# A cross-attention written out by hand: every engine goes through the heads in pairs instead of one by one

## Chip, cores, metric

One NeuronCore of a Trainium2 chip. The metric is the device time of one execution in microseconds (us).

## What is computed

x is 16 sequences of 112 tokens of 256 features, ctx a context of 375 tokens for each. Four layers with residual sums follow each other; the change touches the first.

```python
q, k, v = layernorm(x) @ Wq, ctx @ Wk, ctx @ Wv      # 16 heads of 64
attn = softmax(q @ k.T / 8)                          # per sequence and head: 112 x 375
x = x + (attn @ v) @ Wo + bo
x = x + moe_ffn(layernorm(x))                        # shared expert and the better of two, 256 -> 1024 -> 256
x = x + softmax(mask(layernorm(x) @ ctx.T / 16)) @ ctx
x = x + int8_ffn(layernorm(x))
```

## The kernel before, in words

Each engine has an instruction stream of its own, written by hand, and semaphores order them. The attention (function `batch` of each engine) goes by sequences b; each has two halves c = 0, 1 of eight heads (u = 2b + c counts halves, HH = 8, g = 8u + s counts heads). Batches 1 to 14 are a loop; the first and the last are written apart. A half has eight steps s = 0 to 7, and in each step an engine takes one head and, beside it, one unit of the projections for the next half:

- TensorE, step s: scores of head g (L1236: two matmuls of 128 rows, since the high part and the rest of K stand stacked in k_stack, and the high part and the rest of Q in q_parts), into bank 2 or 3 by turns; then unit s of the next half (L1205: s = 0 is Q, 1 to 4 are K, 5 to 7 are V; it writes bank s % 2); at s = 4 the output projection of the half before (L1276, project_out); at s = 6 turn_tokens (L1198); at even s the V products of the pair that lies four heads back (L1255, mix_pair: 12 matmuls of 64 columns); last, turn_probs of head g-2 (L1248: three transposes into bank 4 or 5). Scores of head g wait until the exponential of g-2 has emptied their bank.
- ScalarE, step s: the high part ("hi") of unit s-1 out of its bank (L528: two halves of 64 partitions for Q and K, one copy for V), tokens_out or heads_out, the exponential of head g with its sum (L582), and at odd s probs_out (L553), the copy of the odd head's transposes out of bank 5.
- VectorE, step s: reciprocal of the sum of head g-1 (L805), the negated maximum of head g (L850), unit_lo of unit s-1 (L786: the rest of Q or K, which frees the bank; V units have none), x_update, normalise, heads_rest (L815), three steps of the next norm (norm2_steps: in c = 1, s = 0 to 4), and at even s probs_out (L809), the copy of the even head's transposes out of bank 4.
- GpSimd: probabilities times reciprocal (L473), head by head. SyncE: loads, and double_q (L383), which copies Q to the other 64 partitions.

A unit k waits until the bank of unit k-2 has been emptied: line 1207, with the semaphore proj_used, which comes from unit_lo for Q and K and from ScalarE for V. V products wait for both copies of their pair (line 1268, probs_t_ready). The order of the instructions inside a step is the order of each engine's queue.

Beside this, the first batch splits weights: piece_hi and piece_lo of an FFN weight (s = 4 and 5 of both halves), wo_hi and wo_lo (c = 1, s = 6 and 7; L592 and L870). In the last half (u = 31) there are no units; there TensorE also takes gate_difference, VectorE split_shared and choose_experts.

Of the kernel before, what the change touches and what calls it, by code (L numbers as in the profile page):

```python
# [15 lines left out]
F32 = mybir.dt.float32  # L16
# [30 lines left out]
def build_program(nc, x, ctx_t, ctx_n, row_mask, wq, wk, wv, wo, bo, gate, ffn_up, ffn_b1, ffn_down, ffn_b2,  # L47
# [10 lines left out]
    HH = H // 2  # L58
# [13 lines left out]
    with ExitStack() as ctx:  # L72
# [242 lines left out]
        def unit_count(f, k):  # L315

            return 4 * f + k // 2 + 1
# [194 lines left out]
        def _(eng):  # L512
# [46 lines left out]
            def round_ctx(b):  # L559

                eng.wait_ge(ctx_loaded, 16 * (b + 1))
                eng.activation(ctx_hi[:, :, :], ctx_raw[:, :, :], ACT.Copy).then_inc(ctx_rounded, 1)

            def batch(b, first=False, last=False):
                for c, u, project, _ in halves(b, last):
                    for s in range(HH):
                        g = HH * u + s
                        r = (HH * c + s) % 4
                        if project and c == 1 and s == 0:
                            eng.wait_ge(proj_ready[1], unit_count(u, 7))  # L570
                            round_ctx(b + 1)
                        leaving = split_unit(first, project, u, c, s)
                        if leaving:
                            unit(*leaving)
                        if s == NORM_STEP + 1 and c == 0 and not last:
                            tokens_out(0, b + 1, heads_bank[1])
                        if s == NORM_STEP + 1 and c == 1 and not first:
                            tokens_out(1, b - 1, heads_bank[0])
                        if s == 3 and not (first and c == 0):
                            heads_out(u - 1, 1 - c)  # L580
                        eng.wait_ge(max_ready, g + 1)
                        eng.activation(probs[r][:, :], bank[2 + s % 2][0:S, 0:C], ACT.Exp,  # L582
                                       bias=neg_max[:, r:r + 1], accum_out=row_sum[:, r:r + 1]) \
                           .then_inc(exp_ready, 1)
# [137 lines left out]
        def _(eng):  # L722
# [82 lines left out]
            def rcp(g, r):  # L805
                eng.wait_ge(exp_ready, g + 1)
                eng.reciprocal(row_rcp[:, r:r + 1], row_sum[:, r:r + 1]).then_inc(rcp_ready, 1)  # L807

            def probs_out(g):  # L809

# [28 lines left out]

            def batch(b, first=False, last=False):  # L840
                for c, u, project, bf in halves(b, last):
                    for s in range(HH):
                        g = HH * u + s
                        n = HH * c + s
# [12 lines left out]
                        if s == WO_STEP + 1 and not (first and c == 0):  # L857
                            eng.wait_ge(bo_added, b if c == 0 else b + 1)
                            x_update(b - 1 if c == 0 else b, u - 1, 1 - c)
# [4 lines left out]
                        if s == 3 and not first:  # L864
                            heads_rest(u - 1, 1 - c)
                        if first and s == WO_STEP + 1:
                            piece_lo(FFN_PIECE + c)
                        if first and c == 1 and s == WO_STEP + 3:
                            eng.wait_ge(wo_rounded, 1)
                            eng.tensor_tensor(wo_lo[:, :, :], wo_sb[:, :, :], wo_hi[:, :, :].bitcast(F32),  # L870
                                              ALU.subtract).then_inc(wo_split, 1)
                        if not first:
# [5 lines left out]
                        if s % 2 == 0 and not (first and n < 2):  # L878
# [61 lines left out]
            rcp(G - 1, 3)  # L940
            probs_out(G - 2)

            heads_rest(2 * B - 1, 1)
# [253 lines left out]
        def _(eng):  # L1197
# [35 lines left out]
                            n += 1  # L1233
                m.then_inc(proj_ready[k % 2], 1)

            def scores(g, u, c, s):  # L1236
                if s == 0:
                    eng.wait_ge(q_doubled, 32 * (u + 1))
                if s % 2 == 0:
                    eng.wait_ge(proj_used[(K_UNIT + s // 2) % 2], unit_count(u, K_UNIT + s // 2))  # L1240
                if positive(g - 1):
                    eng.wait_ge(exp_ready, g - 1)
                for n in range(2):
                    m = eng.matmul(bank[2 + s % 2][0:S, 0:CP], q_parts[c][:, s % 2, n, s // 2, :],  # L1244
                                   k_stack[c][:, s, :], start=(n == 0), stop=(n == 1))
                m.then_inc(scores_ready, 1)

            def turn_probs(g, r):  # L1248
                eng.wait_ge(probs_ready, g + 1)
# [53 lines left out]

            def batch(b, first=False, last=False):
                for c, u, project, bf in halves(b, last):
                    for s in range(HH):
                        g, n = HH * u + s, HH * c + s
                        scores(g, u, c, s)
                        if last and c == 1 and s == 2:
                            eng.wait_ge(gate_step, 4)  # L1310
                            eng.wait_ge(proj_used[1], unit_count(u, 7))
                            gate_difference(0)
                        if project:
                            if first and c == 0 and s == 0:
                                eng.wait_ge(wq_loaded[1], 16)
                            if first and c == 0 and s == K_UNIT:
                                eng.wait_ge(weights_split, 3)
                            if first and c == 0 and s == V_UNIT:
                                eng.wait_ge(weights_split, 4)
                            unit(u + 1, s, 1 - c, bf)  # L1320
                        if s == WO_STEP and not (first and c == 0):
                            project_out(u - 1, 1 - c)
                        if s == NORM_STEP and positive(u):
                            eng.wait_ge(x_added, u)
                        if s == NORM_STEP and c == 0 and not last:
                            turn_tokens(0, b + 1, heads_bank[1])
                        if s == NORM_STEP and c == 1 and not first:
                            turn_tokens(1, b - 1, heads_bank[0])
                        if s % 2 == 0 and not (first and n < 4):
                            back = s < 4  # L1330


                            turned = (B if last else b + 2) if c == 1 else b - 1
# [241 lines left out]
```

## Time and profile before

| | us |
|---|---|
| runs (median of three; lowest to highest) | 1075.41 (1071.13 to 1078.08) |
| the profiled execution | 1072.01 |
| its span in the trace | 1070.2 |
| TensorE busy in the span | 994.7 (93%) |
| VectorE, ScalarE, GpSimd busy | 720.6, 571.1, 239.4 |

The trace is of the execution that took 1072.01; the 1.8 us beside its span lie ahead of and behind it. Matmuls are pipelined: in the rows of TensorE a matmul's duration holds its fill and drain, so that the distance of two starts tells what it costs, not the duration.

### The profile page before, as it was taken

Reading aid. Unit: us, or ns where it says so; the run is one execution under the profiler, and the core shown is the slowest. Engines: PE = TensorE matmul, PEld = TensorE weight load, DVE = VectorE, ACT = ScalarE, POOL = GpSimd, SP = SyncE. Lnnn points to the kernel's source line nnn. Section 1 sums busy time; section 2 is a strip of 40 time slices with the busy share of each in tenths; the row PEclk is TensorE's granted clock in tenths of the full one; section 3 lists DMA queues with packets and bytes.
Section 4 is the critical chain, followed back from the end, with each engine's and each line's share of the span. In section 5 each row is a group of like instructions: output and inputs, shape, how many; then the busy total and the mean of one; then the engine's idle time right before and its main releaser. Section 6 shows DMA issues by size and latency. Waiting matters only on the chain.

```text
span 1070.2 us, 20005 instructions
## 1 busy us (share of the span) xinstructions
PE 994.7 (93%) x6620; PEld 856.2 (80%) x6620; DVE 720.6 (67%) x1894; ACT 571.1 (53%) x1358; POOL 239.4 (22%) x296
## 2 busy tenths in 40 slices
PE   5899999999999999999999999998999999999853
PEld 4778888888888888888888888877998898898733
DVE  6887666676666766777567676776765565664467
ACT  4676666666666566666666666654323323334223
POOL 0232332333323323332333233331000000000114
PEclk9999999999999999999999999999999999999985
DMA  9221010110101101111011010002420300301202
GB/s 279 93 49 46 18 32 17 49 32 17 32 17 49 32 17 32 30 36 32 17 32 45 20 32 17 21 15 81 127 75 15 87 14 16 99 1 46 70 1 69
DMA packets 25198, 48.32 MB, mean 45 GB/s; under 512 B 2640, under 2 KB 17520, under 8 KB 24160
## 3 DMA queue, kind: packets, MB, share of 16 engines
q1 hardware_dynamic: 25168, 47.93, 15.8%
q8 instruction: 17, 0.28, 0.1%
q14 instruction: 13, 0.11, 0.0%
HBM read 31.41 MB, written 1.84 MB: 31 GB/s over the span
## 4 chain that ended last, share of the span: by engine, by line
PE 73%; DVE 18%; issue 5%; DMA 1%; ACT 1%; DVEq 0%; SPq 0%; POOL 0%; ACTq 0%
PE bank L1232 17%; PE bank L1379 11%; PE bank L1445 11%; PE bank L1271 7%; PE bank L1251 7%; PE bank L1214 5%; DVE k_stack L801 5%; PE bank L1292 4%; PE bank L1244 4%; DVE q_parts L793 4%; DVE neg_max L850 2%; PE bank L1408 2%; PE bank L1428 2%; DMA q_parts<-q_parts 1%; DVE row_rcp L807 1%
## 5 line engine op out<-in xcount | busy, mean ns | idle before, releaser
L473 POOL TENSOR_TENSOR probs<-probs,row_rcp 112x375 f32<-112x375 f32 x256 | 208.2, 813 | 494.2 <-DVE row_rcp L807 494.2
L582 ACT ACTIVATE probs<-bank,neg_max 112x375 f32<-112x375 f32 x256 | 146.8, 573 | 227.7 <-DVE neg_max L850 227.2
L812 DVE COPY probs_t<-bank 125x336 f32<-125x336 f32 x128 | 64.9, 507 | 152.0 <-PE bank L1251 151.4
L850 DVE TENSOR_REDUCE neg_max<-bank 112x1 f32<-112x375 f32 x256 | 136.9, 535 | 18.0 <-PE bank L1244 16.9
L1244 PE MATMUL bank<-k_stack,q_parts 128*112 128x376 f32 x512 | 147.8, 370 | 1.2 <-DMA q_parts<-q_parts 1.2
L662 ACT ACTIVATE hid<-bank,b_col 128x448 f32<-128x448 f32 x96 | 60.9, 634 | 160.4 <-PE bank L1445 158.1
L801 DVE TENSOR_TENSOR k_stack<-bank,k_stack 64x376 fp32r<-64x376 f32 x256 | 140.1, 547 | 7.4 <-ACT k_stack L540 1.2
L1251 PE MATMUL bank<-ident,probs 112*125 112x112 f32 x768 | 135.2, 285 | 0.0
L1251 PEld LDWEIGHTS bank<-ident,probs 112*125 112x125 f32 x768 | 112.4, 187 | 24.1
L540 ACT ACTIVATE k_stack<-bank 64x376 fp32r<-64x376 f32 x256 | 121.0, 473 | 4.0 <-PE bank L1232 2.4
L1232 PE MATMUL bank<-ctx_hi,wk_hi 128*128 128x376 f32 x256 | 92.3, 360 | 26.4 <-DVE k_stack L801 16.8
L1018 DVE CAST hid_hi<-hid 128x448 fp32r<-128x448 f32 x96 | 37.7, 392 | 100.1 <-ACT hid L662 99.2
L1271 PE MATMUL bank<-probs_t,v 125*64 125x112 f32 x1536 | 101.8, 267 | 2.5 <-ACT probs_t L556 2.5
L1271 PEld LDWEIGHTS bank<-probs_t,v 125*64 125x64 f32 x1536 | 74.5, 136 | 24.2 <-issue 11.7
L1232 PEld LDWEIGHTS bank<-ctx_hi,wk_hi 128*128 128x128 f32 x256 | 48.0, 187 | 48.1 <-DVE k_stack L801 27.6
L1232 PE MATMUL bank<-ctx_hi,wk_lo 128*128 128x376 f32 x256 | 85.2, 333 | 0.0
L1232 PE MATMUL bank<-ctx_lo,wk_hi 128*128 128x376 f32 x256 | 85.0, 332 | 0.0
L1232 PE MATMUL bank<-wv_hi,ctx_hi 128*125 128x512 f32 x192 | 79.0, 411 | 1.6 <-DVE k_stack L801 1.6
L487 POOL TENSOR_TENSOR x_biased<-x_all,qb_row 112x512 f32<-112x512 f32 x8 | 10.7, 1367 | 291.9 <-PE bank L1379 284.9
L1379 PE MATMUL bank<-hid_hi,down_hi 128*128 128x448 f32 x192 | 75.8, 395 | 0.0
L1232 PE MATMUL bank<-wv_hi,ctx_lo 128*125 128x512 f32 x192 | 75.8, 395 | 0.0
L1232 PE MATMUL bank<-wv_lo,ctx_hi 128*125 128x512 f32 x192 | 75.7, 394 | 0.0
(150 smaller groups left out, 2029.4 us busy)
## 6 DMA issues: line engine op xcount, KB each, us to landing
q_parts<-q_parts SPq DMA_DIRECT2D x64, 224.0 KB, 3.3
ctx_raw<-in_ctx_t SPq DMA_DIRECT2D x16, 375.0 KB, 4.1
stage<-in_ffn_up SPq DMA_DIRECT2D x3, 1024.0 KB, 4.9
stage<-in_ffn_down SPq DMA_DIRECT2D x3, 1024.0 KB, 7.0
stage<-in_ctx_t SPq DMA_DIRECT2D x8, 375.0 KB, 5.1
stage<-in_ctx_n SPq DMA_DIRECT2D x8, 375.0 KB
ring_more<-in_ctx_t SPq DMA_DIRECT2D x8, 375.0 KB, 6.4
ring_more<-in_ctx_n SPq DMA_DIRECT2D x8, 375.0 KB
```

Source lines behind the costliest of these rows:

```text
L473: eng.tensor_tensor(probs[r][:, :], probs[r][:, :], row_rcp[:, r:r + 1].broadcast_to([S, C]), ALU.mult).then_inc(probs_ready, 1)
L540: o = eng.activation(k_stack[cf][rows, 2 * (k - K_UNIT) + e, :], bank[k % 2][rows, 0:CP], ACT.Copy)
L582: eng.activation(probs[r][:, :], bank[2 + s % 2][0:S, 0:C], ACT.Exp, bias=neg_max[:, r:r + 1], accum_out=row_sum[:, r:r + 1]) \
L801: o = eng.tensor_tensor(k_stack[cf][there, h, :], bank[k % 2][here, 0:CP], k_stack[cf][here, h, :].bitcast(F32), ALU.subtract)
L812: eng.tensor_copy(probs_t[0][:, :, :], bank[4][0:CJ, 0:JT * S].rearrange("p (j s) -> p j s", j=JT)) \
L850: eng.tensor_reduce(neg_max[:, n % 4:n % 4 + 1], bank[2 + s % 2][0:S, 0:C], AX.X, ALU.max, negate=True).then_inc(max_ready, 1)
L1232: m = eng.matmul(dest, wp, ap, start=(n == 0), stop=(n == 3 * KT - 1))
L1244: m = eng.matmul(bank[2 + s % 2][0:S, 0:CP], q_parts[c][:, s % 2, n, s // 2, :], k_stack[c][:, s, :], start=(n == 0), stop=(n == 1))
L1251: t = eng.transpose(bank[4 + r % 2][0:CJ, j * S:(j + 1) * S], probs[r][:, j * CJ:(j + 1) * CJ], ident[0:S, 0:S])
L1271: m = eng.matmul(heads_bank[c][DH * e:DH * e + DH, (s // 2) * S:(s // 2 + 1) * S], v_sb[c][:, j, (s + e) * DH:(s + e + 1) * DH], probs_t[e ...
L1379: mm = eng.matmul(bank[3 + k][:, 0:GT], wp, ap, start=(n == 0 and i == 0), stop=(n == STAGES - 1 and i == 2))
L1445: mm = eng.matmul(bank[n % 3][:, 0:GT], wp, ap, start=(i == 0), stop=(i == 3 * KT - 1))
```

## The change

Every stream but GpSimd's and SyncE's goes by pairs of steps, s = 0, 2, 4, 6. What each instruction computes, its buffers and its counts stay.

- TensorE: scores of heads g and g+1 in a row (waiting for the exponentials of both heads of the pair before), V products of the pair four heads back, unit s, project_out at s = 4, transposes of heads g-2 and g-1, unit s+1, turn_tokens at s = 6.
- ScalarE: hi of unit s-1, both exponentials, heads_out at s = 2, hi of unit s, probs_out of head g-1, and behind them tokens_out (s = 6) and the pieces of the first batch.
- VectorE: both maxima, unit_lo of s-1, ctx_rest, normalise, steps of the norm, one reciprocal for two heads, unit_lo of s, x_update, probs_out of head g-2, heads_rest, the pieces, steps of the norm of s+1.

```diff
@@ ScalarE
-                    for s in range(HH):
-                        g = HH * u + s
-                        r = (HH * c + s) % 4
+                    for s in range(0, HH, 2):
+                        g, n = HH * u + s, HH * c + s
...
                         leaving = split_unit(first, project, u, c, s)
                         if leaving:
                             unit(*leaving)
+                        exponentials(g, n % 4)
+                        exponentials(g + 1, n % 4 + 1)
+                        if s == 2 and not (first and c == 0):
+                            heads_out(u - 1, 1 - c)
+                        leaving = split_unit(first, project, u, c, s + 1)
+                        if leaving:
+                            unit(*leaving)
+                        if not (first and n < 2):
+                            probs_out(g - 1)
...
-                        eng.wait_ge(max_ready, g + 1)
-                        eng.activation(probs[r][:, :], bank[2 + s % 2][0:S, 0:C], ACT.Exp,
...
-                        if s % 2 == 1 and not (first and c == 0 and s < 2):
-                            probs_out(g - 2)
@@ VectorE
+            def pair_rcp(g, r):
+                eng.wait_ge(exp_ready, g + 2)
+                eng.reciprocal(row_rcp[:, r:r + 2], row_sum[:, r:r + 2]).then_inc(rcp_ready, 2)
...
-                        if not (first and n < 1):
-                            rcp(g - 1, (n - 1) % 4)
                         eng.wait_ge(scores_ready, g + 1)
-                        eng.tensor_reduce(neg_max[:, n % 4:n % 4 + 1], bank[2 + s % 2][0:S, 0:C], AX.X, ALU.max,
-                                          negate=True).then_inc(max_ready, 1)
+                        largest_score(n % 4)
+                        eng.wait_ge(scores_ready, g + 2)
+                        largest_score(n % 4 + 1)
                         leaving = split_unit(first, project, u, c, s)
                         if leaving and leaving[1] < V_UNIT:
                             unit_lo(*leaving)
...
                         if first:
                             norm1_steps(n)
+                        else:
                             norm2_steps(b - 1, c, s)
...
+                        pair_rcp(g, n % 4)
+                        leaving = split_unit(first, project, u, c, s + 1)
+                        if leaving and leaving[1] < V_UNIT:
+                            unit_lo(*leaving)
+                        if s == WO_STEP and not (first and c == 0):
+                            eng.wait_ge(bo_added, b if c == 0 else b + 1)
+                            x_update(b - 1 if c == 0 else b, u - 1, 1 - c)
+                        if not first:
+                            norm2_waits(b - 1, c, s + 1)
+                        if not (first and n < 2):
                             probs_out(g - 2)
+                        if s == 2 and not first:
+                            heads_rest(u - 1, 1 - c)
...
+                            norm2_steps(b - 1, c, s + 1)
@@ TensorE
+            def pair_scores(g, u, c, s):
...
+                eng.wait_ge(proj_used[(K_UNIT + s // 2) % 2], unit_count(u, K_UNIT + s // 2))
+                if positive(g):
+                    eng.wait_ge(exp_ready, g)
+                for e in range(2):
+                    for n in range(2):
+                        m = eng.matmul(bank[2 + e][0:S, 0:CP], q_parts[c][:, e, n, s // 2, :],
+                                       k_stack[c][:, s + e, :], start=(n == 0), stop=(n == 1))
+                    m.then_inc(scores_ready, 1)
...
-                    for s in range(HH):
+                    for s in range(0, HH, 2):
                         g, n = HH * u + s, HH * c + s
-                        scores(g, u, c, s)
+                        pair_scores(g, u, c, s)
+                        if not (first and n < 4):
+                            back = s < 4
...
+                            mix_pair(u - 1 if back else u, (1 - c) if back else c, (s - 4) % HH, turned)
...
                             unit(u + 1, s, 1 - c, bf)
                         if s == WO_STEP and not (first and c == 0):
                             project_out(u - 1, 1 - c)
+                        if not (first and n < 2):
+                            turn_probs(g - 2, (n - 2) % 4)
+                            turn_probs(g - 1, (n - 1) % 4)
+                        if project:
...
+                            unit(u + 1, s + 1, 1 - c, bf)
...
-                        if s % 2 == 0 and not (first and n < 4):
-                            back = s < 4
...
-                            mix_pair(u - 1 if back else u, (1 - c) if back else c, (s - 4) % HH, turned)
-                        if not (first and n < 2):
-                            turn_probs(g - 2, (n - 2) % 4)
```

## Rows read from the trace of the kernel before

**Rows 1.** The page: busy time by engine, granted clock in 40 slices, chain by engine.
```profile
PE 994.7 (93%) x6620; PEld 856.2 (80%) x6620; DVE 720.6 (67%) x1894; ACT 571.1 (53%) x1358; POOL 239.4 (22%) x296
...
PEclk9999999999999999999999999999999999999985
...
PE 73%; DVE 18%; issue 5%; DMA 1%; ACT 1%; DVEq 0%; SPq 0%; POOL 0%; ACTq 0%
```

**Rows 2.** Windows: attention in mid-run; a half with c = 1; one with c = 0.
```profile
80.00:730.00 650.00, 624.88 (x4715) 536.61 (x4715) 447.01 (x1218) 407.14 (x1041) 203.35 (x252) 1.00 0.11 28
...
402.46:424.56 22.10, 21.29 (x163) 18.33 (x162) 16.06 (x48) 14.17 (x36) 7.20 (x9) 1.00 0.15 38
424.56:446.41 21.85, 21.25 (x163) 18.32 (x162) 14.19 (x36) 13.67 (x35) 6.51 (x8) 1.00 0.08 21
```
(The columns are the length, busy us and count of PE, PEld, DVE, ACT, POOL, then granted clock, DMA share and GB/s.)

**Rows 3.** Groups by line, engine and shape: busy us, mean ns of one, idle before.
```profile
L473 POOL TENSOR_TENSOR probs<-probs,row_rcp 112x375 f32<-112x375 f32 x256 | 208.2, 813 | 494.2 <-DVE row_rcp L807 494.2
L582 ACT ACTIVATE probs<-bank,neg_max 112x375 f32<-112x375 f32 x256 | 146.8, 573 | 227.7 <-DVE neg_max L850 227.2
L801 DVE TENSOR_TENSOR k_stack<-bank,k_stack 64x376 fp32r<-64x376 f32 x256 | 140.1, 547 | 7.4 <-ACT k_stack L540 1.2
L850 DVE TENSOR_REDUCE neg_max<-bank 112x1 f32<-112x375 f32 x256 | 136.9, 535 | 18.0 <-PE bank L1244 16.9
...
L540 ACT ACTIVATE k_stack<-bank 64x376 fp32r<-64x376 f32 x256 | 121.0, 473 | 4.0 <-PE bank L1232 2.4
...
L812 DVE COPY probs_t<-bank 125x336 f32<-125x336 f32 x128 | 64.9, 507 | 152.0 <-PE bank L1251 151.4
...
L793 DVE SCALAR_TENSOR_TENSOR q_parts<-bank,q_parts 64x448 fp32r<-64x448 f32 x64 | 39.5, 617 | 0.7 <-ACT q_parts L535 0.2
...
L535 ACT ACTIVATE q_parts<-bank 64x448 fp32r<-64x448 f32 x64 | 34.4, 537 | 10.3 <-PE bank L1214 10.0
```

**Rows 4.** Timeline of TensorE, half with c = 1: start us, us, what, wait before.
```profile
402.87 1.93 PE L1214 MATMUL bank<-xn_t,wq_sb 128*128 x16
404.74 0.80 PE L1271 MATMUL bank<-probs_t,v 125*64 125x112 f32 x12
405.46 0.58 PE L1251 MATMUL bank<-ident,probs 112*125 112x112 f32 x3
405.81 0.58 PE L1244 MATMUL bank<-k_stack,q_parts 128*112 128x376 f32 x2
406.22 0.34 PE L1232 MATMUL bank<-ctx_hi,wk_hi 128*128 128x376 f32 x1
...
407.25 0.48 PE L1251 MATMUL bank<-ident,probs 112*125 112x112 f32 x3
407.49 0.59 PE L1244 MATMUL bank<-k_stack,q_parts 128*112 128x376 f32 x2
408.32 0.44 PE L1232 MATMUL bank<-ctx_hi,wk_hi 128*128 128x376 f32 x1 [0.24 <-DVE q_parts L793]
408.60 0.33 PE L1232 MATMUL bank<-ctx_lo,wk_hi 128*128 128x376 f32 x1
...
412.30 0.58 PE L1244 MATMUL bank<-k_stack,q_parts 128*112 128x376 f32 x2
413.45 0.44 PE L1232 MATMUL bank<-ctx_hi,wk_hi 128*128 128x376 f32 x1 [0.58 <-DVE k_stack L801]
```

**Rows 5.** Waits over the run: us in total, times, longest us.
```profile
PEld bank L1232 <- DVE k_stack L801: 35.7, 65, 1.4
...
PEld bank L1232 <- DVE q_parts L793: 20.3, 32, 2.0
```

**Rows 6.** Timeline of VectorE at the end of the first batch.
```profile
72.47 2.29 DVE L870 TENSOR_TENSOR wo_lo<-wo_sb,wo_hi 128x2048 fp32r<-128x2048 f32 x1 [1.19 <-ACT wo_hi L592]
```

**Rows 7.** Timeline of TensorE, the last half: first scores, a wait, the FFN's first matmul.
```profile
710.18 0.57 PE L1244 MATMUL bank<-k_stack,q_parts 128*112 128x376 f32 x2
...
718.78 0.38 PE L1292 MATMUL bank<-wo_hi,heads_hi 128*112 128x256 f32 x1 [1.68 <-DVE heads_lo L818]
...
730.48 0.47 PE L1445 MATMUL bank<-xs_hi,up_hi 128*128 128x448 f32 x1
```

More of the change, by code:

```diff
@@ L574, in batch @@
                             unit(*leaving)
-                        if s == NORM_STEP + 1 and c == 0 and not last:
+                        exponentials(g, n % 4)
[7 more added lines that the diff above has]
+                            probs_out(g - 1)
+                        if s == NORM_STEP and c == 0 and not last:
                             tokens_out(0, b + 1, heads_bank[1])
-                        if s == NORM_STEP + 1 and c == 1 and not first:
+                        if s == NORM_STEP and c == 1 and not first:
                             tokens_out(1, b - 1, heads_bank[0])
-                        if s == 3 and not (first and c == 0):
-                            heads_out(u - 1, 1 - c)
-                        eng.wait_ge(max_ready, g + 1)
-                        eng.activation(probs[r][:, :], bank[2 + s % 2][0:S, 0:C], ACT.Exp,
-                                       bias=neg_max[:, r:r + 1], accum_out=row_sum[:, r:r + 1]) \
-                           .then_inc(exp_ready, 1)
-                        if s % 2 == 1 and not (first and c == 0 and s < 2):
-                            probs_out(g - 2)
                         if first and s == WO_STEP:
@@ L803, in unit_lo, with largest_score @@
                     o.then_inc(proj_used[k % 2], 1)
-            def rcp(g, r):
-                eng.wait_ge(exp_ready, g + 1)
-                eng.reciprocal(row_rcp[:, r:r + 1], row_sum[:, r:r + 1]).then_inc(rcp_ready, 1)
+            def largest_score(r):
+                eng.tensor_reduce(neg_max[:, r:r + 1], bank[2 + r % 2][0:S, 0:C], AX.X, ALU.max, negate=True) \
+                   .then_inc(max_ready, 1)
+            def pair_rcp(g, r):
+                eng.wait_ge(exp_ready, g + 2)
+                eng.reciprocal(row_rcp[:, r:r + 2], row_sum[:, r:r + 2]).then_inc(rcp_ready, 2)
             def probs_out(g):
@@ L856, in batch @@
                             ctx_rest(b + 1)
-                        if s == WO_STEP + 1 and not (first and c == 0):
-                            eng.wait_ge(bo_added, b if c == 0 else b + 1)
-                            x_update(b - 1 if c == 0 else b, u - 1, 1 - c)
                         if s == WO_STEP and c == 0 and not last:
@@ L863, in batch @@
                             norm1_steps(n)
[L864 to L872, printed above, removed]
+                        else:
                             norm2_steps(b - 1, c, s)
@@ L877, in batch @@
                             choose_experts(0)
-                        if s % 2 == 0 and not (first and n < 2):
-                            probs_out(g - 2)
+                        pair_rcp(g, n % 4)
[8 more added lines that the diff above has]
+                        if not (first and n < 2):
+                            probs_out(g - 2)
+                        if s == 2 and not first:
+                            heads_rest(u - 1, 1 - c)
+                        if first and s == WO_STEP:
+                            piece_lo(FFN_PIECE + c)
+                        if first and c == 1 and s == WO_STEP + 2:
+                            eng.wait_ge(wo_rounded, 1)
+                            eng.tensor_tensor(wo_lo[:, :, :], wo_sb[:, :, :], wo_hi[:, :, :].bitcast(F32),
+                                              ALU.subtract).then_inc(wo_split, 1)
+                        if first:
+                            norm1_steps(n + 1)
+                        else:
+                            norm2_steps(b - 1, c, s + 1)
             def norm2_waits(b, c, s):
@@ L939, in _ @@
             G = B * H
-            rcp(G - 1, 3)
             probs_out(G - 2)
@@ L1234, in unit @@
                 m.then_inc(proj_ready[k % 2], 1)
-            def scores(g, u, c, s):
+            def pair_scores(g, u, c, s):
                 if s == 0:
                     eng.wait_ge(q_doubled, 32 * (u + 1))
[L1239 to L1246, printed above, removed]
+                eng.wait_ge(proj_used[(K_UNIT + s // 2) % 2], unit_count(u, K_UNIT + s // 2))
[6 more added lines that the diff above has]
+                    m.then_inc(scores_ready, 1)
             def turn_probs(g, r):
@@ L1305, in batch @@
                 for c, u, project, bf in halves(b, last):
-                    for s in range(HH):
+                    for s in range(0, HH, 2):
                         g, n = HH * u + s, HH * c + s
-                        scores(g, u, c, s)
+                        pair_scores(g, u, c, s)
+                        if not (first and n < 4):
+                            back = s < 4
+                            turned = (B if last else b + 2) if c == 1 else b - 1
+                            mix_pair(u - 1 if back else u, (1 - c) if back else c, (s - 4) % HH, turned)
                         if last and c == 1 and s == 2:
@@ L1315, in batch @@
                                 eng.wait_ge(wq_loaded[1], 16)
[L1316 to L1319, printed above, removed]
                             unit(u + 1, s, 1 - c, bf)
@@ L1322, in batch @@
                             project_out(u - 1, 1 - c)
+                        if not (first and n < 2):
+                            turn_probs(g - 2, (n - 2) % 4)
+                            turn_probs(g - 1, (n - 1) % 4)
+                        if project:
+                            if first and c == 0 and s + 1 == K_UNIT:
+                                eng.wait_ge(weights_split, 3)
+                            if first and c == 0 and s + 1 == V_UNIT:
+                                eng.wait_ge(weights_split, 4)
+                            unit(u + 1, s + 1, 1 - c, bf)
                         if s == NORM_STEP and positive(u):
```

8 lines of the change are left out of this document (5 added, 3 removed).

## The prediction, as put on record before the changed kernel ran

> **What bounds the kernel now.** I read the page's shares first: TensorE is busy 93% of the span and carries 73% of the chain that ended last, at a granted clock of nine tenths or more (1.00, its 2.4 GHz level, in the attention's stretch) [rows 1, 2]. So the question is what happens to TensorE's own work and to the gaps in it. The change touches the attention only, 31 projecting halves of about 22 us and a last one without projections. The windows of two halves in mid-run give 22.10 us for a half with c = 1 and 21.85 us for one with c = 0 [rows 2]. The timeline of TensorE then splits a half. Unhindered, scores of a head take 0.41 (405.81 to 406.22), a Q unit 1.86, a K unit 1.03, three transposes 0.24 behind a unit and 0.35 behind V products, V products 0.72 [rows 4]. Two places are longer: the K unit of step 2 starts 0.83 behind its scores instead of 0.41, that of step 4 (c = 1) 1.15 behind, and in each the first matmul takes 0.28 instead of 0.17 (a K unit's 1.03 over its six). That is 0.53 and 0.85 us lost, with 0.1 in step 6 some 1.5 in this half; for c = 0, whose step 4 by the difference of the windows loses 0.2 less, 1.3. The waits say the same: TensorE's weight loads waited 35.7 us in 65 waits for k_stack's rest (L801) and 20.3 us in 32 for q_parts' (L793), 56 us over some 32 halves, 1.75 each with the part that older matmuls cover [rows 5]. Without its gaps a half is 20.6 us of TensorE work.
>
> **TensorE's work after the change.** Every matmul stays. Per pair the order becomes four score matmuls (4 x 0.17 and about 0.1 into the V products: 0.77), V products 0.73, unit s, six transposes (0.56 from 0.24 and 0.35), unit s+1. The V products keep one entry and one exit per pair; behind them now comes a unit, which pays the 0.1 that the transposes paid (0.35 against 0.24 [rows 4]). So a K unit behind V is 1.13, one behind transposes 1.10. K pair: 0.77 + 0.73 + 1.13 + 0.56 + 1.10 = 4.29, against 2 x 0.41 + 2 x 1.03 + 0.72 + 0.09 + 0.35 + 0.24 = 4.28 before. No gain; bounds for a half are -0.1 (no cost between score matmuls) and +0.2 (four units each paying 0.05 more). I take +0.1.
>
> **The waits that go.** Unit k needs the bank of unit k-2, emptied by ScalarE (hi) and VectorE (rest). Between them TensorE now has a whole pair's scores and V products, or scores, V products, a unit and transposes. So the losses of 1.5 and 1.3 nearly vanish. If nothing came instead, 31 halves x 1.4 = 43 us would be gained.
>
> **The wait that comes: V products.** Pair s multiplies the probabilities that pair s-2 turned, and does it right behind its scores; before, a unit lay ahead of it. VectorE's copy of the even head out of bank 4 (L812) stands behind unit_lo(s) in its queue. Behind the copy wait the V products, and behind these unit s and all TensorE work; ScalarE's hi of unit s stands behind both exponentials and heads_out. Laid out with durations of [rows 3] and 0.04 us from engine to engine, from the pair's scores at 0:
> Pair 0: Q starts at 0.77 + 0.73 = 1.50, its last result is there at 1.50 + 1.93 + 0.1 = 3.53 [rows 4]. ScalarE's two (2 x 0.54) end at 4.65, VectorE's two (2 x 0.62) at 5.93, the copy (0.51) at 6.48, V can start at 6.52. TensorE itself is ready at 1.50 + 1.90 + 0.56 + 1.10 + 0.77 = 5.83. Wait: 0.7.
> Pair 2, c = 0: K unit starts at X, result X + 1.29, ScalarE (2 x 0.47) X + 2.29, VectorE (2 x 0.55) X + 3.44, copy X + 4.03; TensorE ready at X + 1.13 + 0.56 + 1.10 + 0.77 = X + 3.56. Wait: 0.5.
> Pair 2, c = 1: VectorE runs three steps of the norm (0.46 together) ahead of the maxima. The first maximum starts 6.83, the second ends 7.83, its exponential 8.52; heads_out (0.54) to 9.06, hi of K to 10.03, rest 11.18, copy 11.72, so V at 11.77. TensorE, whose second K unit waited 0.14 for the rest of the one before, is ready at 10.94. Wait: 0.8.
> Pairs 4 and 6: TensorE has the output projection and V units of 1.39 to 1.46 each there, the copy is 0.4 us early. GpSimd's two products (0.81 each [rows 3]) follow a reciprocal at about 3.0 and end at 4.8, over 3 us before their transposes in the next pair: no wait.
> Sum: c = 1 waits 0.7 + 0.14 + 0.8 = 1.7 against 1.5, c = 0 1.2 against 1.3. With +0.1 of work +0.3 and 0.0, mean +0.15 per half, 29 halves: +4.4 us. The trace of before shows V products waiting for a copy hardly at all, so the new wait is bounded: below by 0, above by the longest wait that any unit has now (2.0 us less what is hidden, about 1.3 per place). I take the layout, since its durations are all measured; the ends go into the range.
>
> The Trainium skill (TensorE: Matmul & The Clock Gate, Part 1, engine queue depth) has VectorE and ScalarE as strict first-in-first-out and TensorE as able to pull weight loads, but not matmuls, ahead. If matmuls too could pass a waiting one, the sum would lack the V waits and be about 1.3 us per half shorter; the trace speaks for the rule, as scores and transposes behind a waiting K unit never start before it [rows 4].
>
> **Ends of the stretch.** The first batch: wo_hi and wo_lo (VectorE's 2.29 us from 72.47 [rows 6]) move behind probs_out, at the end of pair 6 with c = 1, and the next pair's maxima stand behind wo_lo. By the same layout their exponentials come some 4 us late and the next V products 2.7 us, against about 1.1 us that this costs now: +2 (0 to +4). The last half takes 20.30 us (710.18 to 730.48 [rows 7]) of which TensorE waited about 5: heads_lo alone 1.68. By pairs the rest of the heads is ready sooner, and laid out in the same way (pairs starting at 0, 2.4, 6.0, 10.4, last V products to 17.0) it takes 17: -3 (-5 to 0).
> Sum: +4.4 + 2 - 3 = +3.4 us on the profiled execution's own 1072.0, thus 1075.4, +0.3%. That execution lies 0.3% below the median of 1075.4, so the forecast is 1079 us on the median's scale.
>
> **Rivals.**
> (a) Faster: the V wait is hidden. If K and Q rests and the copy finish 0.5 us sooner than laid out (each link of hi, rest and copy beginning 0.1 to 0.2 before the end of the one ahead, as back-to-back operations of one engine do), waits of a half fall from 1.45 to about 0.6: 30 x -0.85 + 3 = -22, 1054 us. For it: the rests are the only thing that TensorE waits for now [rows 5]. Against: Q's chain of pair 0 has no slack in it, each link is a measured duration.
> (b) Slower: lateness adds up. VectorE's work of a c = 1 K pair is 2 x 0.53 + 2 x 1.11 + 0.15 + 0.51 + 0.62 + 6 x 0.19 = 5.6 us against TensorE's 4.29. If the maxima of the next pair come late enough that its exponentials, which both stand before hi of unit s, hold up hi in every K pair and not in c = 1's alone, each V wait grows by some 0.5 us: 30 x (0.15 + 1.0) - 1 = +34, 1109; by half of that, 1092. It decides from the point where the second exponential ends later than the result of unit s, in c = 0 at 8.16 against 8.52 in my layout, 0.4 us of slack.
> (c) It does not do what it says: scores of a pair wait for both exponentials of the pair before. They end 2.3 us into a pair of 4.3, at worst 3.5 with norm steps, so no wait; if half the pairs waited 0.3 us: 128 x 0.15 = +19, 1098.
>
> **Chances.** Forecast, no change that can be told: 0.53. (a) and lesser forms of it: 0.17. (b) 0.22, (c) 0.08. About 1% is what a measurement of this kernel can tell from no change. Range 1060 to 1100: from a V wait about 0.6 us per half shorter than laid out (the nearer part of (a)) to (c), with the half of (b) inside; the likeliest case alone is 1069 to 1088, from the bounds of the work (-0.2 and +0.1 on my +0.1, -6 to +3) and of the two ends (-4 to +5).
>
> **What would show it.** After the change: L1232's waits for k_stack and q_parts below 15 us together; in their place waits of L1271 for probs_t L812, 0.5 to 0.8 us, two per half, some 40 us; a c = 1 half of 22.3 to 22.4 and a c = 0 half of 21.8 to 21.9; TensorE's busy time within 5 us of 994.7; the last half near 17. Wrong, if L1271 waits under 20 us (then (a)), if L1244 waits for the exponentials (then (c)), or if V waits are over 1.2 each (then (b)).

## The result and the profile after

The changed kernel took 1082.72 us (median of 13 runs, 1080.62 to 1086.08) against 1075.45 us before (13 runs, 1071.13 to 1079.31): ratio 1.0067, 95% interval 1.005 to 1.0084. So +7.3 us (+5.4 to +9.0 by the interval), where +3.6 was forecast: a small loss that the runs do tell from none. The experiments below ran in two later series, with the kernel before beside them (medians 1076.37 and 1075.32 us) and without the changed kernel; where a text below says that a run is so many us under the changed kernel, that is against 1082.72. The page of the changed kernel, busy time, clock and chain, which answer to [rows 1]:

```profile
PE 990.7 (91%) x6620; PEld 860.9 (79%) x6620; DVE 712.5 (66%) x1766; ACT 577.4 (53%) x1358; POOL 233.3 (22%) x296
...
PEclk9998999999999999999999999999999999999985
...
PE 73%; DVE 11%; ACT 8%; issue 6%; DMA 2%; DVEq 0%; ACTq 0%; SPq 0%; POOL 0%
```

TensorE's busy time barely moved (990.7 us against 994.7), the time went into its gaps. ScalarE and VectorE now take turns on the chain (8% and 11%, before 1% and 18%). The waits of the changed kernel (us, times, longest; TensorE and its weight loads), against [rows 5]:

```profile
PE bank L1290 <- DVE probs_t L823: 35.8, 50, 1.9
...
PE bank L1263 <- DMA q_parts<-q_parts: 4.7, 1, 4.7
PE bank L1290 <- issue: 5.3, 13, 0.4
...
PE bank L1250 <- DVE k_stack L807: 2.7, 3, 1.1
...
PEld bank L1250 <- DVE k_stack L807: 6.3, 19, 1.4
PEld bank L1250 <- DVE q_parts L799: 2.9, 2, 1.8
```

(PE: matmuls. PEld: weight loads, which wait beside them.) The units' waits for the rests (now L807 and L799) are gone, but for a few at the start and 0.2 us in each half with c = 1, and the V products (L1290) wait instead. Where they do is in the timeline of TensorE; first a half with c = 1, then the two pairs that wait in one with c = 0:

```profile
415.34 0.91 PE L1263 MATMUL bank<-k_stack,q_parts 128*112 128x376 f32 x4
416.18 0.80 PE L1290 MATMUL bank<-probs_t,v 125*64 125x112 f32 x12
416.91 2.04 PE L1232 MATMUL bank<-xn_t,wq_sb 128*128 x16
...
420.49 0.85 PE L1263 MATMUL bank<-k_stack,q_parts 128*112 128x376 f32 x4
421.96 0.80 PE L1290 MATMUL bank<-probs_t,v 125*64 125x112 f32 x12 [0.62 <-DVE probs_t L823]
...
427.43 0.80 PE L1290 MATMUL bank<-probs_t,v 125*64 125x112 f32 x12 [0.83 <-DVE probs_t L823]
...
398.59 0.85 PE L1263 MATMUL bank<-k_stack,q_parts 128*112 128x376 f32 x4
400.05 0.80 PE L1290 MATMUL bank<-probs_t,v 125*64 125x112 f32 x12 [0.62 <-DVE probs_t L823]
...
403.59 0.85 PE L1263 MATMUL bank<-k_stack,q_parts 128*112 128x376 f32 x4
404.85 0.80 PE L1290 MATMUL bank<-probs_t,v 125*64 125x112 f32 x12 [0.41 <-issue]
```

Unhindered, V products start 0.77 us behind the scores (388.28 to 389.05 in another pair of this trace). Here it is 1.47 in the pair behind Q (420.49 to 421.96), 1.26 in the next pair with c = 0 (403.59 to 404.85), and 1.68 with c = 1 (its scores start at 425.75): 0.70, 0.49 and 0.91 us lost. The chain behind the 421.96, on VectorE and ScalarE:

```profile
418.98 1.09 ACT L535 ACTIVATE q_parts<-bank 64x448 fp32r<-64x448 f32 x2 [0.60 <-PE bank L1232]
...
420.11 1.26 DVE L799 SCALAR_TENSOR_TENSOR q_parts<-bank,q_parts 64x448 fp32r<-64x448 f32 x2 [1.46 <-ACT q_parts L535]
421.40 0.51 DVE L823 COPY probs_t<-bank 125x336 f32<-125x336 f32 x1
```

Q's last result is there at 418.95, ScalarE's part ends 420.07, VectorE's 421.37, the copy 421.91, and 0.05 later TensorE goes on. VectorE stood idle for 1.46 us ahead of the rest, with the transposes that the copy takes out of bank 4 ready since 419.27: the copy only stood behind it. The windows of the two halves, which answer to [rows 2]:

```profile
415.34:437.91 22.57, 21.11 (x163) 18.36 (x162) 15.93 (x43) 14.40 (x36) 7.01 (x9) 1.00 0.14 37
437.91:459.81 21.90, 20.87 (x163) 18.26 (x162) 13.85 (x31) 13.90 (x35) 6.33 (x8) 1.00 0.08 21
```

Against the kernel before that is +0.47 us in c = 1, +0.05 in c = 0. Between the two profiled executions (spans 1070.2 and 1084.3) the 14.1 us are, by the starts of each half's first scores: 28 halves in mid-run +7.0; the half ahead of them, the first of batch 1, +4.0 (27.11 against 23.09 us); the last half -2.3 (17.97 against 20.30 [rows 7]); the first batch +1.8; and +3.6 ahead of the first scores, which start at 31.6 us instead of 27.98. The last 339.7 us, the other layers, are the same to 0.1. The 3.6 us are hardly a part of the change: the scores wait there for the second copy of Q (TensorE waits 4.69 us), which is issued at 17.29 us before and 17.36 after and lands at 27.93 and 31.55, behind the load of wo_sb, issued at 10.63 and 10.72, landed at 26.42 and 29.73. In the ten profiles of this study, whatever the kernel, the scores start anywhere from 27.3 to 31.6 us. Of the first batch, the first half swings as well (21.1 to 23.7 us, e5 left aside); the second half's 22.86 against 22.30 us stands alike in e3 and e8, and so belongs to the change. Left are +7.0 + 4.0 - 2.3 + 0.6 = +9.3 us for this pair of executions, against +7.3 of the medians; the 2 us between are not accounted for, but these are single executions, and in the first half of batch 1 the clock alone can make 0.9 us (see the end).

### The profile page after: what moved, and what is told of

It is laid out like the page before. It is cut to its first block, busy times and chain, and to the rows that moved or that the text cites. A ratio compares the mean times of both kernels' runs of the same rounds, so it can differ in the third digit from the quotient of the medians.

```text
span 1084.3 us, 19992 instructions
## 1 busy us (share of the span) xinstructions
PE 990.7 (91%) x6620; PEld 860.9 (79%) x6620; DVE 712.5 (66%) x1766; ACT 577.4 (53%) x1358; POOL 233.3 (22%) x296
## 4 chain that ended last, share of the span: by engine, by line
PE 73%; DVE 11%; ACT 8%; issue 6%; DMA 2%; DVEq 0%; ACTq 0%; SPq 0%; POOL 0%
PE bank L1250 18%; PE bank L1401 11%; PE bank L1467 11%; PE bank L1290 7%; PE bank L1232 6%; PE bank L1263 5%; PE bank L1270 4%; PE bank L1311 4%; ACT q_parts L535 3%; DVE probs_t L823 2%; DVE q_parts L799 2%; PE bank L1430 2%; ACT probs L567 2%; PE bank L1450 2%; DVE neg_max L813 1%
## 5 line engine op out<-in xcount | busy, mean ns | idle before, releaser
L473 POOL TENSOR_TENSOR probs<-probs,row_rcp 112x375 f32<-112x375 f32 x256 | 202.5, 812 | 514.1 <-DVE row_rcp L818 514.1
L567 ACT ACTIVATE probs<-bank,neg_max 112x375 f32<-112x375 f32 x256 | 144.4, 571 | 107.7 <-DVE neg_max L813 107.7
L813 DVE TENSOR_REDUCE neg_max<-bank 112x1 f32<-112x375 f32 x256 | 128.2, 542 | 66.4 <-PE bank L1263 65.2
L807 DVE TENSOR_TENSOR k_stack<-bank,k_stack 64x376 fp32r<-64x376 f32 x256 | 140.0, 547 | 29.7 <-ACT k_stack L540 25.5
L1290 PE MATMUL bank<-probs_t,v 125*64 125x112 f32 x1536 | 102.5, 268 | 41.8 <-DVE probs_t L823 35.8
L1290 PEld LDWEIGHTS bank<-probs_t,v 125*64 125x64 f32 x1536 | 75.8, 137 | 77.8 <-DVE probs_t L823 33.4
L1263 PE MATMUL bank<-k_stack,q_parts 128*112 128x376 f32 x512 | 111.4, 340 | 6.2 <-DMA q_parts<-q_parts 4.7
L1270 PE MATMUL bank<-ident,probs 112*125 112x112 f32 x768 | 104.6, 272 | 0.0
L1250 PE MATMUL bank<-ctx_hi,wk_hi 128*128 128x376 f32 x256 | 98.9, 386 | 4.4 <-DVE q_parts L799 2.2
L1270 PEld LDWEIGHTS bank<-ident,probs 112*125 112x125 f32 x768 | 99.5, 190 | 3.9 <-issue 0.4
L1263 PEld LDWEIGHTS bank<-k_stack,q_parts 128*112 128x112 f32 x512 | 85.8, 176 | 11.2 <-DMA q_parts<-q_parts 5.1
L544 ACT ACTIVATE v<-bank 125x512 f32<-125x512 f32 x96 | 57.2, 596 | 56.4 <-PE bank L1250 55.4
L1250 PE MATMUL bank<-wv_hi,ctx_hi 128*125 128x512 f32 x192 | 84.1, 438 | 0.7 <-DVE k_stack L807 0.6
```

The costliest lines, as they stand in the source:

```text
L473: eng.tensor_tensor(probs[r][:, :], probs[r][:, :], row_rcp[:, r:r + 1].broadcast_to([S, C]), ALU.mult).then_inc(probs_ready, 1)
L567: eng.activation(probs[r][:, :], bank[2 + r % 2][0:S, 0:C], ACT.Exp, bias=neg_max[:, r:r + 1], accum_out=row_sum[:, r:r + 1]).then_inc(exp ...
L807: o = eng.tensor_tensor(k_stack[cf][there, h, :], bank[k % 2][here, 0:CP], k_stack[cf][here, h, :].bitcast(F32), ALU.subtract)
L813: eng.tensor_reduce(neg_max[:, r:r + 1], bank[2 + r % 2][0:S, 0:C], AX.X, ALU.max, negate=True) \
L1250: m = eng.matmul(dest, wp, ap, start=(n == 0), stop=(n == 3 * KT - 1))
L1263: m = eng.matmul(bank[2 + e][0:S, 0:CP], q_parts[c][:, e, n, s // 2, :], k_stack[c][:, s + e, :], start=(n == 0), stop=(n == 1))
```

## Experiments

**e1: the copy ahead of the rest.**

```diff
@@ VectorE, changed kernel
                         pair_rcp(g, n % 4)
+                        if not first:
+                            norm2_waits(b - 1, c, s + 1)
+                        if not (first and n < 2):
+                            probs_out(g - 2)
                         leaving = split_unit(first, project, u, c, s + 1)
...
-                        if not first:
-                            norm2_waits(b - 1, c, s + 1)
-                        if not (first and n < 2):
-                            probs_out(g - 2)
```

> The changed kernel with one edit on VectorE: the copy of the even head's transposes out of bank 4 goes ahead of the rest (unit_lo) of unit s instead of behind it. Theory (V products wait because this copy stands behind unit_lo, which waits for ScalarE's hi of unit s): the waits of V products for VectorE fall from 35.8 us to under 5, a c = 1 half from 22.57 to about 20.8 and a c = 0 half from 21.90 to about 20.7, 31 halves by 1.4 to 1.5 us, so 1037 to 1043 us against 1082.7. Rival A (the pair order itself is too tight: V products then wait for ScalarE's copy, which stands behind hi of unit s): at most half of it is gained, 1058 to 1068 us. Rival B (TensorE's own work grew): no more than 5 us change.

Measured: 1047.49 us (4 runs), ratio to before 0.9721 (0.9697 to 0.9746). V products wait for VectorE 1.8 us in all. The windows of its two halves:

```profile
394.26:415.50 21.24, 21.00 (x164) 18.32 (x162) 16.00 (x43) 14.42 (x36) 7.02 (x9) 1.00 0.15 40
415.50:436.23 20.73, 20.73 (x163) 18.23 (x162) 14.03 (x31) 13.84 (x35) 6.34 (x8) 1.00 0.08 22
```

With c = 0 TensorE has no gap at all: 20.73 busy of 20.73. The place of one instruction per pair, the copy, in one queue was worth 35 us against the changed kernel and 28 against the kernel before, so both rivals fall. But 1047.5 is 4.5 us above the range given, and c = 1 missed its 20.8 by 0.4: TensorE waits there for a K rest.

```profile
403.09 0.44 PE L1250 MATMUL bank<-ctx_hi,wk_hi 128*128 128x376 f32 x1 [0.24 <-DVE k_stack L807]
```

**e2: V products behind unit s.**

```diff
@@ TensorE, changed kernel
                         pair_scores(g, u, c, s)
-                        (mix_pair and its lines)
...
                             unit(u + 1, s, 1 - c, bf)
+                        (mix_pair and its lines)
                         if s == WO_STEP and not (first and c == 0):
```

> The changed kernel with one edit on TensorE: the V products stand behind unit s, as they did before the change, instead of ahead of it. Theory: the late copy is then covered by a unit of 1.03 us, V products wait for it less than 5 us in all; in its place the K unit of step 2 comes 0.7 us sooner and waits 0.2 to 0.3 us for Q's rest; a half of about 21.0 us, in all 1042 to 1052 us. Rival A (the copies are late by more than a unit covers, or every unit now waits for its bank): 1065 us or more. Rival B (work grew): within 5 us of 1082.7.

Measured: 1050.78 us (4 runs), ratio 0.9768 (0.9745 to 0.979), halves of 21.43 and 21.03 us. The other end of the same wait: the late copy stays late, and a unit covers it. Over the floor of 20.73 are left 0.30 us with c = 0 and 0.70 with c = 1, where K units come sooner than their banks.

**e3: wo_lo on GpSimd.**

```diff
@@ VectorE, changed kernel, end of the first batch
-                            eng.wait_ge(wo_rounded, 1)
-                            eng.tensor_tensor(wo_lo[:, :, :], ...).then_inc(wo_split, 1)
@@ GpSimd
             batch(0)
+            eng.wait_ge(wo_rounded, 1)
+            eng.tensor_tensor(wo_lo[:, :, :], ...).then_inc(wo_split, 1)
```

> The changed kernel with wo_lo (2.29 us on VectorE at the end of the first batch) done by GpSimd behind the probabilities of that batch instead. Theory (the next pair's maxima stand behind wo_lo, so the first half of batch 1 takes 27.1 us instead of 21.9, part of it at the lower of the two granted clocks): that half falls to 23 to 24.5 us, the whole by 3 to 4 us, to about 1079. Rival (wo_hi on ScalarE alone makes the half long, or GpSimd's slow pass holds up the probabilities as long): within 1 us of 1082.7 or slower.

Measured: 1079.01 us (12 runs), ratio to before 1.0023 (1.0006 to 1.004), 3.7 us under the changed kernel, and the two intervals do not meet. The first half of batch 1 takes 22.30 us instead of 27.11, a larger gain than the expected 23 to 24.5. What the changed kernel does there, in TensorE's timeline, and the granted clock of 82 to 93 us:

```profile
83.61 0.94 PE L1263 MATMUL bank<-k_stack,q_parts 128*112 128x376 f32 x4 [1.28 <-ACT probs L567]
86.42 1.39 PE L1290 MATMUL bank<-probs_t,v 125*64 125x112 f32 x12 [1.86 <-DVE probs_t L823]
87.73 0.68 PE L1250 MATMUL bank<-ctx_hi,wk_hi 128*128 128x376 f32 x1
...
88.53 0.52 PE L1250 MATMUL bank<-ctx_hi,wk_lo 128*128 128x376 f32 x1
88.84 0.52 PE L1250 MATMUL bank<-ctx_hi,wk_hi 128*128 128x376 f32 x1
```

```profile
82.00:93.00 11.00, 7.85 (x38) 6.95 (x38) 6.75 (x15) 6.54 (x18) 3.16 (x4) 0.69 0.16 42
```

The maxima stand behind wo_lo, so scores wait 1.28 us for an exponential and V products 1.86 us for a copy. And behind these two gaps the matmuls come 0.31 us apart (88.53 to 88.84) instead of 0.17: the lower of the two levels, 1.2 GHz, on average 0.69 of full speed in this stretch. In e3 the longest gap of that half is 0.94 us, and the clock is 1.00 throughout (70 to 92 us). GpSimd needs 4.60 us for what took VectorE 2.29, beside its other work.

```profile
79.82 4.60 POOL L480 TENSOR_TENSOR wo_lo<-wo_sb,wo_hi 128x2048 fp32r<-128x2048 f32 x1 [0.78 <-ACT wo_hi L601]
```

**e4: heads_out behind hi of unit s.**

```diff
@@ ScalarE, changed kernel
-                        if s == 2 and not (first and c == 0):
-                            heads_out(u - 1, 1 - c)
                         leaving = split_unit(first, project, u, c, s + 1)
                         if leaving:
                             unit(*leaving)
+                        if s == 2 and not (first and c == 0):
+                            heads_out(u - 1, 1 - c)
```

> The changed kernel with one edit on ScalarE: heads_out (0.54 us) goes behind hi of unit s instead of ahead of it. Theory (the second V wait of a c = 1 half, 0.9 us, is a chain that runs through heads_out, while in a c = 0 half ScalarE has time left there): the wait falls to 0.4 us in c = 1 and stays 0.5 in c = 0, 15 x 0.5 = 7 us less, about 1076. Rival (the wait is set by VectorE's total work, the norm's steps among it, not by ScalarE's queue): no change beyond 2 us.

Measured: 1079.21 us (12 runs), ratio 1.0032 (1.0012 to 1.0053), 3.5 us under the changed kernel (the intervals touch; the halves settle it). The c = 1 half falls from 22.57 to 22.29 us, the c = 0 half stays at 21.91. V products of the pair behind the K unit with c = 1:

```profile
418.05 0.84 PE L1263 MATMUL bank<-k_stack,q_parts 128*112 128x376 f32 x4
419.45 0.80 PE L1290 MATMUL bank<-probs_t,v 125*64 125x112 f32 x12 [0.56 <-DVE probs_t L823]
```

1.40 us behind the scores, 0.63 lost instead of 0.91. The direction, and that c = 0 does not move, are the chain's; the size is half of what was expected. Counted from the scores of the pair before, hi starts 0.42 us sooner (3.62 instead of 4.04), but the rest only 0.28 (4.76 instead of 5.04). VectorE, first in the changed kernel, then in e4:

```profile
425.53 1.11 DVE L807 TENSOR_TENSOR k_stack<-bank,k_stack 64x376 fp32r<-64x376 f32 x2 [0.31 <-ACT k_stack L540]
```

```profile
417.35 0.17 DVE L818 RECIPROCAL row_rcp<-row_sum 112x2 f32<-112x2 f32 x1
417.55 1.11 DVE L807 TENSOR_TENSOR k_stack<-bank,k_stack 64x376 fp32r<-64x376 f32 x2
```

The 0.31 us for which VectorE stood idle ahead of the rest are gone: the rest now follows at once what stands ahead of it in VectorE's own queue (maxima, the rest of unit s-1, three norm steps, the reciprocal). That idle time is all that a sooner hi can give.

**e8: the norm's steps ahead of the reciprocal.** (In c = 1 the three steps of s + 1 go from the end of a pair's VectorE list to behind those of s.)

```diff
@@ VectorE, changed kernel
                             norm2_steps(b - 1, c, s)
+                            if c == 1:
+                                norm2_steps(b - 1, c, s + 1)
...
-                        else:
+                        elif c == 0:
                             norm2_steps(b - 1, c, s + 1)
```

> The changed kernel with only the edit on the norm's steps of e7; the copy stays behind unit_lo. Theory: in the c = 1 half the chain maxima, exponentials, heads_out, hi, rest, copy starts 0.46 us sooner, the second V wait falls from 0.9 to about 0.5 us and the K unit's wait of 0.2 goes; half from 22.57 to 22.1, 15 x 0.45 = 7 us less, about 1076. Rival (VectorE's total work sets the wait): no change beyond 2 us from 1082.7.

Measured: 1076.42 us (12 runs), ratio 1.0004 (0.9986 to 1.0022), 6.3 us under the changed kernel. Halves 22.27 and 21.90. The gain is about as large as expected, but not where it was put. In the half it is only 0.30 of 0.45 us, over 14 halves 4.2 us; the profiles put 1.2 more in the last half (16.78 against 17.97) and 0.9 in the first half of batch 1 (26.24 against 27.11), which has c = 0 and is not touched by the edit; there the clock differs (see the end). The V wait stays, 0.86 us instead of 0.91.

```profile
419.23 0.85 PE L1265 MATMUL bank<-k_stack,q_parts 128*112 128x376 f32 x4
420.86 0.80 PE L1292 MATMUL bank<-probs_t,v 125*64 125x112 f32 x12 [0.77 <-DVE probs_t L823]
```

What went is the K unit's wait in the pair before it: from scores to scores that pair takes 5.00 us (414.23 to 419.23) instead of 5.26 (420.49 to 425.75). TensorE comes to the V products 0.26 us sooner by that, and the copy ends only 0.31 sooner (6.38 us behind the scores of the pair before instead of 6.69), not 0.46: now all six norm steps stand between the rest of unit s-1 and that of unit s, and VectorE has no idle time ahead of the latter, as in e4.

```profile
418.76 0.17 DVE L818 RECIPROCAL row_rcp<-row_sum 112x2 f32<-112x2 f32 x1
418.96 1.11 DVE L807 TENSOR_TENSOR k_stack<-bank,k_stack 64x376 fp32r<-64x376 f32 x2
```

So the K unit's wait goes by the place of the three steps, with VectorE's total the same. The V wait that is left in e4 and e8 hangs on VectorE's own work from the maxima on; there the rival is right in part.

**e5: TensorE's old stream with the new ones of the others.** The edit puts scores() and TensorE's batch() of the kernel before in place of the changed ones.

> The changed kernel with TensorE's whole stream (scores, units, V products, transposes one step at a time) as before the change, ScalarE and VectorE by pairs as after it. Theory (what counts is what an instruction stands behind in the queues): the rest of unit s-1 now stands behind the maximum of head g+1, whose scores TensorE gives only one step later, so K units wait for their bank some 1.5 to 2 us at four steps of a half; a half of 26 to 29 us, in all 1200 to 1290 us. Rival (the pair order of TensorE is what costs, the order of the other two is harmless): 1070 to 1080 us.

Measured: 1328.48 us (2 runs), ratio 1.2356 (1.2302 to 1.241), halves of 28.6 to 31.1 us in mid-run. Its waits of TensorE, and one pair of it:

```profile
PE bank L1250 <- DVE k_stack L807: 112.4, 65, 1.9
PE bank L1250 <- DVE q_parts L799: 31.2, 17, 2.2
PE bank L1250 <- DVE ctx_lo L738: 23.7, 15, 1.6
```

```profile
402.61 0.57 PE L1262 MATMUL bank<-k_stack,q_parts 128*112 128x376 f32 x2
404.96 0.44 PE L1250 MATMUL bank<-ctx_hi,wk_hi 128*128 128x376 f32 x1 [1.78 <-DVE k_stack L807]
405.24 0.33 PE L1250 MATMUL bank<-ctx_lo,wk_hi 128*128 128x376 f32 x1
405.41 0.36 PE L1250 MATMUL bank<-ctx_hi,wk_lo 128*128 128x376 f32 x1
405.58 0.51 PE L1250 MATMUL bank<-ctx_hi,wk_hi 128*128 128x376 f32 x1
405.88 0.52 PE L1250 MATMUL bank<-ctx_lo,wk_hi 128*128 128x376 f32 x1
```

The K unit comes 2.35 us behind its scores instead of 0.41: scores, the maximum of that very head, then the rest that frees the bank, one behind the other. That is the expected order of events, and the run is longer by 38 us than the top of the range. Part of that is the clock: it falls behind such gaps (0.17 apart at 405.24, 0.30 at 405.58), the run's mean is 0.917 where the others have 0.98. The pair order on two engines without the third costs 23% against the changed kernel.

**e6: e1 and e3 together.**

> The copy of the even head ahead of unit_lo (as in e1) and wo_lo on GpSimd (as in e3) together. Theory: the two costs lie in different places, so both gains hold, 1047.5 less 3 to 4 us: 1043 to 1045 us; the first half of batch 1 falls from 24.6 us to about 21. Rival (with the copy early, VectorE's 2.29 us are hidden or GpSimd's pass is not): within 1 us of e1's 1047.5.

Measured: 1041.62 us (4 runs), ratio 0.97 (0.9665 to 0.9734). The first half of batch 1 takes 21.61 us instead of 24.57. That is 5.9 us under e1 by the medians, 1.4 under the range given; but the intervals of the two ratios overlap widely, and what shows that both gains hold is the half's 3.0 us, with the halves in mid-run as in e1 (21.23 and 20.73).

**e7: e6 and the edit of e8 together.**

> As e6, and in c = 1 the norm's steps of s+1 (three small operations of VectorE) go ahead of the reciprocal instead of standing between a pair's end and the next pair's maxima. Theory: what is left of a c = 1 half above a c = 0 half in e1 (21.23 against 20.73 us) is the second K unit waiting for unit_lo, which stands behind maxima that these steps delay by 0.46 us; the half falls to 20.8 to 20.9, 15 x 0.4 = 6 us less than e6, 1037 to 1040 us. Rival (the difference is the heavier VectorE load of c = 1 wherever its parts stand): less than 2 us below e6.

Measured: 1037.36 us (5 runs, 1035.56 to 1037.63), ratio 0.9642 (0.9615 to 0.9669), in the range given, 4.3 us under e6 and under both kernels by 38 and 45 us. Its two halves:

```profile
387.26:408.20 20.94, 20.81 (x164) 18.24 (x162) 16.06 (x43) 14.42 (x36) 7.01 (x9) 1.00 0.15 40
408.20:428.93 20.73, 20.73 (x163) 18.23 (x162) 14.02 (x31) 13.81 (x35) 6.32 (x8) 1.00 0.08 22
```

VectorE's busy time in the c = 1 half is that of e1 (16.06 against 16.00), and yet the half is 0.3 us shorter: it was the place of the three steps, not their weight (with the copy ahead of the rest, no V wait hangs on them). These halves are now bound by TensorE's own work.

## Why the prediction was right, point by point

- *TensorE's work.* Taken as +0.1 us per half (-0.1 to +0.2) on 20.6. The c = 0 half without a gap, in e1 and e7, takes 20.73: +0.13. The unit behind the V products does pay what the transposes paid.
- *The waits that go.* The units' 28 us of gaps behind L801 and L793 fell to about 5, with the weight loads' to 9.2, under the 15 given. Right. The 43 us named there, if nothing came instead, were counted from the kernel before: e1 has 28 of them with one edit, e7 38 with three, part of it at the ends.
- *The V wait.* This is the mechanism of the forecast, and it came as described: L1290 waits 36 to 41 us in all for a copy, where some 40 were given (with the 5.3 us put down to no releaser: all 13 end 0.10 us behind a copy, as 404.85 behind 404.75). 0.7 laid out and 0.70 measured behind Q; 0.5 and 0.49 in c = 0; 0.8 and 0.91 in c = 1. The chain was right link by link, but for VectorE's own queue, which in c = 1 is only 0.31 us ahead of ScalarE's part: e1 takes away its last link, e4 and e8 one each of those that only c = 1 has, and c = 0 does not react to either. VectorE did stand idle ahead of the rest, as layouts by queue show and sums of work do not.
- *The halves.* c = 0 21.8 to 21.9 forecast, 21.90 measured; c = 1 22.3 to 22.4, 22.57. The c = 1 term was 0.2 us short, over 15 halves 3 us: 0.1 in the V wait, and 0.1 in the K unit that waits for a rest behind the delayed maxima (0.14 given, 0.25 by the pair's length in e8). So +4.4 became +7.0.
- *The ends.* The last half -3 (17 us), measured -2.3 (17.97). The first batch's end +2, measured +4.0, in the range of 0 to +4: the maxima behind wo_lo were in the layout (2.7 us for the V products), the fall of the clock at the two gaps was not. e2, where wo_lo stands in the same place of VectorE's queue and the clock stays at 1.00 (under another order of TensorE, though), loses 3.2 us in that half over its halves in mid-run, against 1.2 in the kernel before: the +2 of the forecast. That is the term that was sized worst.
- *The sum.* +3.4 us forecast, +9.3 in the parts that belong to the change, +7.3 in the medians: 1079 against 1082.7. The direction is right, the size is half of the measured one, and all three terms missed to the same side, so no errors cancelled. "No change that can be told" holds only by the bar of 1% that the prediction set itself; 13 runs of each kernel told to 0.17%.
- *Slips in the working.* VectorE's work in rival (b) adds up to 5.7 us, not 5.6. The page's granted clock is nine tenths or more except in its last two slices (8 and 5), which lie in the other layers. Neither moves the forecast.
- *Rivals.* (a) would have needed the copy in time; it takes an edit (e1). (b) did not come: the lateness of a c = 1 pair is worked off in pair 4, the halves repeat to 0.01 us. e5 shows a maximum in that chain at every K unit, but under another order of TensorE, so it puts no price on (b). (c): scores wait for exponentials twice, 1.9 us in all, both in the first half of batch 1.

That V products are matmuls that nothing passes is used in both directions. By the Trainium skill (TensorE: Matmul & The Clock Gate, Part 1), TensorE's queue can pull weight loads ahead of matmuls. The trace agrees in so far as no matmul goes ahead of a waiting one: in each wait shown above the bank of unit s is free 0.5 us before the copy ends (421.37 against 421.91 behind Q), and still unit s starts behind the V products; e2, which puts the unit ahead by hand, gives 32 us back.

## To carry to other kernels

When several in-order engines share a pipeline, write down for each wait what stands ahead of the releasing instruction in its queue, and lay one period out with measured durations: here it gave the new waits to 0.1 us where busy shares said nothing. Look also at how long the engine idles ahead of each link: 0.31 us of it was all that a sooner hi could give in e4. An instruction whose input is ready goes ahead of one whose input is late; a copy on which the bottleneck waits does not belong behind a chain of other engines (35 us here against the changed kernel, 28 against the one before). Work grouped in pairs is grouped in all streams at once: without TensorE's it cost 23% here (e5), where all three together, with the copy, wo_lo and the norm's steps placed better, give 3.6% over the kernel before (e7).

## What was not expected of the hardware

- Two gaps of TensorE of 1.28 and 1.86 us, ending at 83.61 and 86.42, came with 6.8 us at the lower clock (0.50 of full speed from 85.8 to 92.6), while gaps of 0.6 to 0.8 us twice in every half left it at 1.00. With wo_lo away from VectorE that half is 4.8 us shorter (e3), for a delay of 2.29 us. How long the clock stays low is not fixed by the two gaps: the same half of the changed kernel, of e8 with gaps of 1.29 and 1.86 us, and of e2 with gaps of 1.34 and 1.33 us:

```profile
76.95:104.06 27.11, 23.96 (x161) 20.93 (x161) 16.71 (x34) 16.04 (x37) 7.91 (x10) 0.87 0.07 18
```

```profile
73.67:99.91 26.24, 22.68 (x161) 19.60 (x161) 16.61 (x34) 15.92 (x37) 7.90 (x10) 0.93 0.07 19
```

```profile
71.80:96.07 24.27, 21.52 (x161) 18.20 (x161) 16.61 (x34) 15.72 (x37) 7.91 (x10) 1.00 0.08 21
```

  In e8 it is low for 3.4 us (83.0 to 86.4), in e2 not at all. What decides between them, these runs do not show.
- The time of the first Q copies' landing differs by 4 us from one execution to the next (first scores at 27.3 to 31.6 us), behind the load of wo_sb, which lands 3.3 us later in the slower of the two executions above though it is issued at the same time. A single profile of such a kernel can't be used to tell 3 us.
